# Local attention of a two-layer block: an even and an odd head together in halves of TensorE's array

**Trace summary.** One profiled execution on the slowest core, in us unless ns is written; L12 is line 12 of the kernel. 1 busy time (PEld: TensorE's weight loads), 2 busy tenths in 40 slices (PEclk: granted clock), 3 DMA queues, 4 the chain that ended last, 5 costly groups with the idle time before them and its releaser, 6 DMA issues.

```text
span 4114.1 us, 62688 instructions; the slowest of 8 cores (4103.5 to 4114.1 us)
## 1 busy us (share of the span) xinstructions
PE 3739.6 (91%) x19712; PEld 1656.1 (40%) x19712; DVE 2353.1 (57%) x3584; ACT 1732.4 (42%) x2907; POOL 875.1 (21%) x1642
## 2 busy tenths in 40 slices
PE   6589999899998999989999899989999899999977
PEld 2133434334443344433344344433444344443433
DVE  3564664555655556555666466564666645666443
ACT  2243443435444353543444444344544435443432
POOL 2012122221212212122221222222121221212111
PEclk9679999999999999999999999999999999999988
DMA  9358667795867958679696776979577695867657
GB/s 187 67 72 145 90 106 122 113 171 79 125 126 114 174 78 134 116 117 168 102 159 98 138 124 101 160 111 166 93 115 138 106 170 85 121 108 117 109 91 138
DMA packets 268763, 499.42 MB, mean 121 GB/s; under 512 B 27504, under 2 KB 44144, under 8 KB 267424
## 3 DMA queue, kind: packets, MB, share of 16 engines
q0 software_dynamic: 242320, 444.77, 70.2%
q1 hardware_dynamic: 26128, 50.64, 3.8%
HBM read 889.63 MB, written 33.55 MB: 224 GB/s over the span
## 4 chain that ended last, share of the span: by engine, by line
PE 78%; DVE 10%; issue 5%; ACT 5%; DMA 1%; DVEq 0%; POOL 0%; ACTq 0%; POOLq 0%
PE ps L603 29%; PE ps L620 13%; PE ps L531 5%; PE ps L673 4%; PE ps L468 4%; PE ps L659 3%; PE ps L645 3%; PE ps L440 3%; PE ps L490 3%; PE ps L641 2%; PE ps L646 2%; DMA sb<-ws 1%; PE ps L555 1%; PE ps L643 1%; ACT sb L1153 1%
## 5 line engine op out<-in xcount | busy, mean ns | idle before, releaser
L603 PE MATMUL ps<-sb 128*128 128x512 bf16 x5632 | 1268.1, 383 | 62.2 <-ACT sb L1056 29.1
L338 POOL DMA_DIRECT2D sb<-wm x1088 | 581.4, 539 | 2050.7 <-PE ps L603 898.8
L603 PEld LDWEIGHTS ps<-sb 128*128 128x128 bf16 x5632 | 541.2, 98 | 743.9 <-issue 135.5
L620 PE MATMUL ps<-sb 128*128 128x512 bf16 x2816 | 769.8, 380 | 20.7 <-DVE sb L868 20.7
L881 DVE TENSOR_REDUCE sb<-ps 128x1 f32<-128x640 f32 (+4 forms) x512 | 379.2, 741 | 415.0 <-PE ps L646 413.4
L1139 ACT ACTIVATE sb<-ps,sb 128x512 bf16<-128x512 f32 x352 | 242.4, 689 | 864.9 <-PE ps L603 864.4
L1145 ACT ACTIVATE sb<-ps,sb 128x640 f32<-128x640 f32 (+4 forms) x512 | 373.4, 729 | 551.2 <-DVE sb L881 551.0
L868 DVE SCALAR_TENSOR_TENSOR sb<-ps,sb 128x512 bf16<-128x512 f32 x352 | 262.1, 746 | 553.3 <-ACT sb L1139 552.7
L468 PE MATMUL ps<-sb 128*128 128x512 bf16 x1536 | 341.4, 381 | 45.1 <-DMA sb<-ws 28.9
L1153 ACT COPY sb<-ps 128x640 bf16<-128x640 bf16 (+4 forms) x512 | 316.5, 618 | 32.6 <-PE ps L659 32.5
L890 DVE TENSOR_SCALAR sb<-sb 128x640 bf16<-128x640 f32 (+4 forms) x512 | 264.9, 517 | 88.7 <-DVE sb L886 81.2
(11 more groups left out here) (93 smaller groups left out, 3938.5 us busy)
## 6 DMA issues: line engine op xcount, KB each, us to landing
sb<-wm POOLq DMA_DIRECT2D x960, 256.0 KB, 5.7
sb<-ws POOLq DMA_DIRECT2D x256, 256.0 KB, 5.3
sb<-wa POOLq DMA_DIRECT2D x256, 256.0 KB, 5.0
sb<-wm POOLq DMA_DIRECT2D x128, 192.0 KB, 5.1
sb<-x SPq DMA_DIRECT2D x8, 2048.0 KB, 17.7
x1sp<-sb SPq DMA_DIRECT2D x8, 2048.0 KB, 23.9
sb<-x1sp POOLq DMA_DIRECT2D x8, 2048.0 KB, 17.8
y<-sb SPq DMA_DIRECT2D x32, 512.0 KB, 11.9
```

The source lines that it names most:

```text
L338: eng.dma_start(out=ring[i % RING][:, 0:n], in_=src[:, 0:n]).then_inc(s_ring[i % RING], 16)
L603: mm = eng.matmul(bank(2 * (j % 2) + o), w[:, t * 128:(t + 1) * 128], hb[:, t, :], start=t == 0, stop=t == 7)
L620: mm = eng.matmul(bank(ht % 2), w[:, jj * 128:(jj + 1) * 128], h3[:, j, :], start=j == 0, stop=j == NJ - 1)
```

**Timings so far.**

| | before |
|---|---|
| time, median of 3 runs (lowest to highest) | 4117.51 us (4113.47 to 4382.5) |
| profiled execution, its own time | 4115.67 us |
| its span on the slowest core | 4114.1 us |
| TensorE (PE) busy | 3739.6 us, 91% |
| VectorE (DVE) busy | 2353.1 us, 57% |
| ScalarE (ACT) busy | 1732.4 us, 42% |
| GpSimd (POOL) busy | 875.1 us, 21% |
| granted TensorE clock, mean | 0.967 of full speed |

**Reference program.**

```python
bk, bv = (look_around(bk), look_around(bv))   # this window of 512 keys and the one before
sim = jnp.einsum('bhwid,bhwjd->bhwij', bq, bk)
mask = (i < j) | (i > j + WINDOW) | (j == -1)
sim = jnp.where(mask, -jnp.finfo(sim.dtype).max, sim)
attn = jax.nn.softmax(sim, axis=-1)
out = jnp.einsum('bhwij,bhwjd->bhwid', attn, bv)
...
x = x + o @ wo
...
h = a * jax.nn.gelu(g, approximate=False)
x = x + h @ w2 + b2
```

**Change tried.** Two heads (e = 0, 1) of one block of queries form a pair; 16 pairs make a stage. The scores of the two heads are in rows 0 to 63 and 64 to 127 of the array, one directly behind the other, and each head has one score buffer of its own. The exponential writes bfloat16 and no sum; the division is no longer done on the probabilities. Turned probabilities of all four query blocks of a pair of heads are kept in SBUF by key block. Values are multiplied once for the whole 512 queries, per key block, the two heads in columns 0 to 63 and 64 to 127; the same matmuls with ones in place of the values give the sums. VectorE takes the reciprocal of the sums (512 columns in four pieces) and multiplies the output. TensorE still adds the masks. w2 has one bank instead of two in such a stage, and its matmuls are spread over 18 steps by a table. wo begins with three of its four head pairs.

```diff
-NSTEP = NU + 3
+NSTEP = NP + 2
+W2_IN = ((5, 6), (5, 6), (4, 4), (3, 4), (3, 4)) * 3 + ((5, 6), (5, 6), (0, 22))
+W2_END = {1: 0, 4: 1, 6: 2, 9: 3, 11: 4, 14: 5, 16: 6}
...
+    def blocks_of(k, p):
+        return range(p % 4 if PARTS[k + 1][1] % 4 else 4, p % 4 + 5)
+    def width(k, p):
+        return 128 * len(blocks_of(k, p))
+    def sims(k, p, e):
+        return psum[:, (2 + 2 * e) * 512:(2 + 2 * e) * 512 + width(k, p)]
+    def WB(k, ht):
+        return 0 if k in K_A else ht % 2
...
+        def simm(k, p):
+            l, c = PARTS[k + 1]
+            th, ri = p // 4, p % 4
+            if p:
+                for e in range(2):
+                    eng.wait_ge(s_ex, n_ex[k, p - 1, e])
...
+            cur, prev = 512 * (c % 2), 512 * ((c + 1) % 2)
+            if c % 4 == 0:
+                runs = [(cur, 0, (ri + 1) * 128)]
+            elif cur:
+                runs = [(ri * 128, 0, 512), (cur + ri * 128, 512, 640)]
+            else:
+                n = (4 - ri) * 128
+                runs = [(prev + ri * 128, 0, n)] + ([(cur, n, 512)] if ri else []) + [(cur + ri * 128, 512, 640)]
+            W = width(k, p)
+            for i, (k0, c0, c1) in enumerate(runs):
+                at_start, at_end = i == 0 and c % 4, c1 == W
+                for e in range(2):
+                    p0 = 64 * e
+                    eng.matmul(sims(k, p, e)[:, c0:c1], q_bf[p0:p0 + 64, th, ri * 128:(ri + 1) * 128],
+                               kbuf[l][p0:p0 + 64, th, k0:k0 + c1 - c0], start=True, stop=not (at_start or at_end))
+                for e in range(2):
+                    if at_start:
+                        eng.matmul(sims(k, p, e)[:, 0:128], identb, mask[:, 0:128], start=False, stop=True)
+                    elif at_end:
+                        eng.matmul(sims(k, p, e)[:, W - 128:W], identb, mask[:, 128:256], start=False,
+                                   stop=True).then_inc(s_sim, 1)
+        def turn(k, p, e):
+            if p or e:
+                eng.wait_ge(s_pt, n_pt[k, p - 1 + e, 1 - e])
...
+            eng.wait_ge(s_ex, n_ex[k, p, e])
+            out = bank(6).bitcast(BF16)
+            for i in range(len(blocks_of(k, p))):
+                mm = eng.transpose(out[:, i * 128:(i + 1) * 128],
+                                   att[2 * (p % 2) + e][:, i * 128:(i + 1) * 128], identb)
+            mm.then_inc(s_tp, 1)
+        def over_keys(k, th, out, sem_, lhs):
+            blocks = (4, 3, 2, 1, 0, 5, 6, 7) if PARTS[k + 1][1] % 4 else (4, 5, 6, 7)
+            for i in blocks:
+                q0, q1 = max(i - 4, 0) * 128, min(i + 1, 4) * 128
+                for e in range(2):
+                    mm = eng.matmul(bank(out, 64 * e, 64 * e + 64, q0, q1), lhs(i, e), pt[th % 2][e][:, i, q0:q1],
+                                    start=i == 4, stop=i == 7)
+            mm.then_inc(sem_, 1)
...
+        def sums(k, th):
+            over_keys(k, th, 1, s_su, lambda i, e: one)
...
                 for s in range(NSTEP):
+                    for half, n in enumerate(W2_IN[s]):
+                        if half == 0:
+                            if s < NP:
+                                simm(k, s)
+                        elif s % 4 == 1 and s >= 5:
+                            av(k, (s - 5) // 4)
+                        if 1 <= s <= NP:
+                            turn(k, s - 1, half)
+                        if half and s >= 6 and (s % 4 == 2 or s == NSTEP - 1):
+                            sums(k, (s - 5) // 4)
+                        if k in K_M:
+                            for i in range(done, done + n):
+                                w2(k, i)
+                            done += n
...
VectorE
-            eng.tensor_scalar(att[u % 3][:, 0:W], ex[u % 3][:, 0:W], sm[u % 4][:, 2:3], None,
-                              OP.mult).then_inc(s_at, 1)
+            eng.reciprocal(o_r[:, c0:c1], bank(1, c0=c0, c1=c1)).then_inc(s_rc, 1)
+            eng.wait_ge(s_rc, n_rc[k, th, i])
+            eng.tensor_tensor(o_bf[:, th, c0:c1], bank(7, c0=c0, c1=c1), o_r[:, c0:c1], OP.mult).then_inc(s_ob, 1)
...
ScalarE
                 for s in range(NSTEP):
+                    if 1 <= s <= NP:
+                        turned(k, s - 1, 0)
+                        turned(k, s - 1, 1)
+                    if s < NP:
+                        soft(k, s, 0)
+                        soft(k, s, 1)
```

More of the change, by code:

```diff
@@ L27 @@
 WIN = 512
-NU = 32
+NP = 16
 NEG = np.float32(-3.0e38)
@@ L153, in build_program @@
     prm = take(144 * 4)
+    one = take16(64)
     eps = take(32)
@@ L172, in build_program @@
     tab = tiles(take16(4 * CK), 4)
-    m_var, m_inv, o_var, o_inv = (take(CK * 4) for _ in range(4))
+    lnraw = take(4 * CK * 4)
+    m_var, m_inv, o_var, o_inv = (lnraw[:, i * CK:(i + 1) * CK] for i in range(4))
     n_std, n_inv = take(CK * 4), take(CK * 4)
@@ L188, in build_program @@
     r_b = [part(20480 + i * 1024, 1024, BF16) for i in range(2)]
-    ex = [part(i * 2560, 2560) for i in range(3)]
-    att = [part(7680 + i * 1280, 1280, BF16) for i in range(3)]
-    pt = [part(11520 + i * 1280, 1280, BF16) for i in range(3)]
+    att = [part(i * 1280, 1280, BF16) for i in range(4)]
+    pt = [[tiles(part(5120 + i * 8192, 8192, BF16), 8) for i in range(2)], [hb, tiles(lnraw.bitcast(BF16), 8)]]
+    o_r = n_std
     def xc(c):
@@ L208, in bcast @@
         return ap.unsqueeze(1).to_broadcast([128, n, CK])
[L210 to L217, removed]
+    def blocks_of(k, p):
[6 more added lines that the diff above has]
+        return 0 if k in K_A else ht % 2
     LNG, LNB, QS, KS, B1A, B1G, B2 = 0, 8, 16, 17, 18, 40, 62
     s_const, s_mask = sem("const"), sem("mask")
-    s_zero, n_zero = sem("zeroed"), 5
+    s_zero, n_zero = sem("zeroed"), 6
     s_ring = [sem(f"ring{i}") for i in range(RING)]
@@ L228, in build_program @@
     s_y = [sem(f"y{i}") for i in range(3)]
-    R8, R4, R2, RJ, RU = range(8), range(4), range(2), range(NJ), range(NU)
+    R8, R4, R2, RJ = range(8), range(4), range(2), range(NJ)
     CS, CF = list(S_OF.values()), list(F_OF.values())
@@ L287, in build_program @@
     s_qk, n_qk = sem("qk"), order(K_A, R8)
[L289 to L297, removed]
+    RP = range(NP)
+    s_sim, n_sim = sem("sim"), order(K_A, RP, R2)
+    s_mx, n_mx = sem("sim_max"), order(K_A, RP, R2)
+    s_ex, n_ex = sem("sim_exp"), order(K_A, RP, R2)
+    s_tp, n_tp = sem("attn_turned"), order(K_A, RP, R2)
+    s_pt, n_pt = sem("attn_t"), order(K_A, RP, R2)
+    s_av, n_av = sem("attn_v"), order(K_A, R4)
+    s_su, n_su = sem("attn_sum"), order(K_A, R4)
+    s_rc, n_rc = sem("sum_inv"), order(K_A, R4, R4)
+    s_ob, n_ob = sem("o_bf"), order(K_A, R4, R4)
     s_za, n_za = sem("w1a_sum"), order(K_M, RJ)
@@ L354, in loads_of_w1 @@
                     load(("w1", k, j, o), wm_in[l, 2 * j + o])
+        eng.memset(one, 1.0).then_inc(s_zero, 1)
         eng.memset(eps, 1e-5).then_inc(s_zero, 1)
@@ L430, in wo @@
         def wo(k):
[L431 to L441, removed]
+            eng.wait_ge(s_ex, n_ex[k - 1, NP - 1, 1])
+            eng.wait_ge(s_ob, n_ob[k - 1, 2, 3])
+            for m0 in (0, 4):
+                for i0, i1 in ((0, 3), (3, 4)) if m0 == 0 else ((0, 4),):
+                    for m in range(m0, m0 + 4):
+                        if m % 2 == 0 and i0 == 0:
+                            weights(("wo", k, m // 2))
+                        if m >= 4:
+                            eng.wait_ge(s_xw, n_xw[k, m - 4])
+                        if i1 == 4 and m == 0:
+                            eng.wait_ge(s_ob, n_ob[k - 1, 3, 3])
+                        w = ring[at_ring["wo", k, m // 2] % RING]
+                        for i in range(i0, i1):
+                            c0 = (m % 2) * 512 + i * 128
+                            mm = eng.matmul(bank(WOB[m % 4]), w[:, c0:c0 + 128], o_bf[:, i, :], start=i == 0,
+                                            stop=i == 3)
+                        if i1 == 4:
+                            mm.then_inc(s_zw, 1)
         def m_stats(k):
@@ L502, in o_stats @@
                 if k in S_OF and k >= 0:
-                    eng.wait_ge(s_pt, n_pt[k - 1, NU - 1])
-                    eng.wait_ge(s_ob, n_ob[k - 1, 3])
+                    eng.wait_ge(s_ob, n_ob[k - 1, 3, 3])
                 elif k in F_OF and k in K_A:
@@ L507, in o_stats @@
                 elif k in F_OF:
-                    eng.wait_ge(s_pt, n_pt[NS - 2, NU - 1])
-                    eng.wait_ge(s_ob, n_ob[NS - 2, 3])
+                    eng.wait_ge(s_ob, n_ob[NS - 2, 3, 3])
             casts, squares = (xs0, xs1) if k in S_OF else (xs0[:, 0:4, :], xs0[:, 4:8, :])
@@ L613, in w2 @@
                 eng.wait_ge(s_h3, n_h3[k, NJ - 1])
+            elif j == 0 and ht >= 1 and WB(k, ht) == WB(k, ht - 1):
+                eng.wait_ge(s_x2, n_x2[k, ht - 1])
             elif j == 0 and ht >= 2:
@@ L619, in w2 @@
             w = ring[at_ring["w2", k, ht, p] % RING]
```

(113 more changed lines are left out.)

**Outcome.** New time over old: 1.0124, so slower.

Two executions took 4165.77 and 4168.0 us, against 4113.47 to 4117.51 us in four before: the ratio is 1.0124, 95% interval 1.0107 to 1.0142. The median of all six executions, 4375.33 us, holds four in which the clock of one die or of both stood lower; all ratios here leave such executions out, and each trace is read on a core of a die where it did not.

The account below looks back on a forecast made before the run. A pair's chain was to bound full stages: fifteen steps 79 us, first step 4.5, value blocks 2.7, last two steps 10, making 96 against 93. Twelve add 35 us, four short ones return 10 to 20: 4135 us, range 4030 to 4230.

Parts of the forecast that it names:

- the four stages with short rows: Short-row stages: copies and exponentials about half as long, so these four stages give back some 10 to 20 us.
- the matmuls with wo behind each stage: wo behind each attention stage: the prediction names no added time for it.
- A pair's chain of 5.3 us: Full stage: scores, turns, copies, two exponentials and handovers make a 5.3 us step; stage 96 us against 93.
- TensorE is spared some 10 us of a stage: TensorE in a full stage: cheaper scores and values save some 10 us if two halves run at once.
- Twelve full stages add some 35 us: Twelve full attention stages, each 96 us against 93, together add some 35 us.
- The rival, TensorE's work alone with the waits hidden: Full stages: TensorE's work alone sets the end, each loses some 10 us, about 3980 us; over 2% faster: chance 0.2.

**Why the prediction had the chain right and the short stages wrong.**

The main cause of the outcome is the order on ScalarE in a step: both copies of the pair before stand ahead of both exponentials, and the next scores wait for the second of these. The work that TensorE was spared became waiting. In one full stage TensorE's busy time fell from 86.45 to 76.31 us, and the stage still grew from 93.1 to 96.9 us. With nothing but these four ScalarE instructions put in the order copy, exponential, copy, exponential, the kernel took 4044 us in place of 4166 us, 1.8% less than before the change where the change had been 1.2% slower.

The prediction said 4135 us, some 18 us slower, within 2%; measured were about 51 us (4116.78 times 0.0124). The step that failed is the term for the four stages with short rows: they were to give back 10 to 20 us and added 5.6 us. Besides, the matmuls with wo behind each stage, a term put at nothing, added 10.8 us.

- *A pair's chain of 5.3 us paces a full stage, 96 us against 93.* Right in the mechanism, and in the sum partly by luck. The step is 5.05 us and the stage 96.9 us. Scores and masks took 0.83 us where 0.95 was estimated, two exponentials 1.48 where 1.60 was taken. The first scores of a stage wait 1.84 us for VectorE's last product of the feed-forward, which was not foreseen and made up for what the steps had spared: from the first score to wo it is 95.0 us, 80.2 to the scores of the last pair and 14.8 from there.
- *TensorE is spared some 10 us of a stage, if two halves of the array run at once.* Right: 10.1 us. Two score matmuls of 512 columns, one per half, took 0.33 us to the mask that follows, where one alone had taken 0.31 us (1150.63 to 1150.94 in the kernel before).
- *Twelve full stages add some 35 us.* Right: 38.1 us.
- *The four stages with short rows give back 10 to 20 us, since copies and exponentials are about half as long there.* This is the step that failed: the four went from 274.5 to 280.0 us. TensorE was spared 27.0 us in them and waited 32.5 us more. The first one, which has no w2 to hide a wait, grew from 62.6 to 67.6 us; the other three, now at 69.3 to 72.0 us, changed by 0.9 us or less each. Copies took 0.27, 0.37, 0.48 and 0.58 us for 128, 256, 384 and 512 keys, two exponentials 0.63, 0.84, 1.06 and 1.27 us: on average 0.62 and 0.64 of the 0.69 and 1.48 us for 640 keys, and not half. Against half of the predicted lengths, a step's two copies and two exponentials are 0.32 us longer, some 20 us over 64 steps (an estimate from these rows, if all of it counts). That the chain paces these stages too shows in the kernel with the reordered ScalarE: there the four took 266.0 us.
- *The matmuls with wo cost nothing more.* Not considered. By the split into three and one head pairs the first four sums end together, and the second half waits 0.30 us for VectorE; it is some 0.5 us at 13 of the 16 stages. At two others it is 1.2 us. At the first stage it is 2.2 us: nothing hides VectorE's last output there, and TensorE waits 2.36 us for it. Together 10.8 us.
- *The rival, TensorE's work alone with the waits hidden, at about 3980 us.* It did not come about. With the sums cut to one key block the matmuls of values and sums fell by 47 us and the time by 21 us, while the wait for the exponentials grew by 25 to 31 us. With the masks left out, 0.44 us less ahead of the first turn of a step took 0.43 us off the step, and 56 to 78 us off the time.

The granted clock had a small part. The step at 1174.22 us of the changed kernel took 6.02 us; from 1174.4 to 1177.6 the clock was 0.50, the lower of the two levels (1.2 GHz), after 10 us in which TensorE had been busy for 6.66 us at 2.4 GHz. Six steps of the twelve full stages were longer than the usual by about 1 to 1.5 us each, some 7 us in sum, and each of the six holds some 3.4 us at a clock of 0.50. It goes with the waits: with ScalarE reordered, no full stage has such a stretch after its first 7 us, and no step is stretched so.

What wasn't tried is a second score buffer for each head, which would cut the chain at another place, and there is no room for it as the kernel stands: scores, turns, values, sums and w2 fill all eight banks of PSUM.

**What to carry to other kernels.**

When work is taken off the busiest engine, write down for one turn of the loop what each instruction waits for, across engines and in each engine's own order: if the longest such circle is longer than the work that is left to that engine, the difference becomes waiting (here a step of 5.05 us with 3.21 us of TensorE's work in it). Interleave two streams on an in-order engine so that an instruction that waits for another engine never stands ahead of one that is ready. An instruction is worth what it takes from that circle: here 0.44 us of masks paid 0.43 us per step, and the sums under half of their time (21 of 47 us). Work that shrinks with the width of its tile needn't shrink in proportion: a copy of a fifth of the columns took 0.27 us for 0.69.

**What the hardware showed.**

Changing between halves and the whole array has a price that is not in the columns, as far as these rows show. In the kernel before, a matmul of 128 columns took 0.16 to 0.17 us to the next start where the next used another part of the array (the mask at 1150.94, the scores at 1151.11), and 0.06 us where it did not (the mask at 1151.27, w2 at 1151.33):

```profile
1150.63 0.39 PE L641 MATMUL ps<-sb 64*128 64x512 bf16 x1
1150.94 0.23 PE L643 MATMUL ps<-sb 128*128 128x128 bf16 x1
1151.11 0.23 PE L645 MATMUL ps<-sb 64*128 64x128 bf16 x1
1151.27 0.23 PE L646 MATMUL ps<-sb 128*128 128x128 bf16 x1
1151.33 0.38 PE L620 MATMUL ps<-sb 128*128 128x512 bf16 x1
```

In the changed kernel two masks in a row took 0.21 us to the next scores, so the pair paid the change once. The Trainium skill, page "TensorEngine Tiling (Array Packing)", section "Tiling Modes", "Key Properties", says that a change of tiling mode drains TensorE and that different tiles can load weights and multiply in parallel. The trace agrees with a cost at the change, 0.17 us against 0.06 us, and with multiplying in parallel, 0.33 us for two half-array matmuls of 512 columns against 0.31 us for one; that a drain is its reason no run here shows.

VectorE's reciprocal took 0.95 us for 128 columns read from PSUM, 3.8 us for the four pieces, where one of 512 columns from SBUF, elsewhere in both kernels, took 3.34 us in one instruction. It is mostly hidden; in the first stage, which has no w2 matmuls to hide it, TensorE waited 2.36 us for the output that stands behind it.
